# Last edge stage of a four-layer graph network: three-part remainders, receiver terms and the sum with x rerouted to TensorE, PSUM and DMA

## The diff under test

In the last edge stage alone:
- GpSimd no longer subtracts the parts. TensorE puts the sender terms R in PSUM bank 6 by an fp32 multiplication with the identity and subtracts the first and then the second part by bf16 multiplications with minus the identity (`lessb`, made once on GpSimd); ScalarE copies each remainder out as bf16.
- Only the sender terms are split. The receiver terms P stay fp32: a DMA copies them from Y to PSRC (SBUF to SBUF, 256 KB per group), TensorE transposes them, and in step 6 one fp32 matmul per graph takes the place of three bf16 ones, with PTL in fp32.
- The sum with x is made on TensorE: X times the identity in fp32 into bank 7, and the transposes of FM on top of it; ScalarE copies bank 7 to OUT, which is stored. VectorE's addition is gone.
- The places in the seven steps move: maximum with the virtual rows on VectorE from q=5 to q=0 of the next group, the sum to q=1, first remainder to q=1, second and the transposes of P to q=3, `vt` to q=5, `un` to q=6.
- ScalarE waits for the opening spread (now four bf16 multiplications with identb) only before its first seed.

```diff
@@ -158,6 +158,7 @@
+        lessb = sb("lessb", [128, 128], BF16)
...
@@ -326,10 +327,10 @@
         c = Carve()
         c(EDGES_END)
-        PARTS = [c(3 * EC // 2, BF16).rearrange("p (k w n) -> p k w n", k=3, w=2) for _ in range(2)]
-        REM = c(EC).rearrange("p (w n) -> p w n", w=2)
+        QPARTS = [c(3 * GC // 2, BF16).rearrange("p (k n) -> p k n", k=3) for _ in range(2)]
+        PSRC = [c(GC), c(GC)]
+        OUT = [c(GC), c(GC)]
         PTL = [c(N), c(N)]
-        PTLB = [c(N // 2, BF16) for _ in range(2)]
         YT = [c(GC), c(GC)]
         FM = [c(GC), c(GC)]
         PT = [c(GC), c(GC)]
...
@@ -522,6 +523,9 @@
                                  by4(X[:, k * GC:(k + 1) * GC])).then_inc(s_out, 16)
                 sp.wait_ge(s_out, 16 * G)
             with sp.Else():
+                def load_p(T, v):
+                    sp.dma_start(PSRC[v], Y[:, gsl(T)]).then_inc(s_l3["ps"], 16)
+
                 def batch3(T, v):
                     sp.dma_start(PTL[v], late[bass.ds(T, 1), :, 2 * N:3 * N].rearrange("a p n -> (a p) n"))\
                       .then_inc(s_bt[v], 16)
...
@@ -529,8 +533,8 @@
                         sp.dma_start(BD[v][q * VG:(q + 1) * VG, q * N:(q + 1) * N],
                                      late[bass.ds(T, 1), q * VG:(q + 1) * VG, N:2 * N].rearrange("a p n -> (a p) n"))\
                           .then_inc(s_bt[v], 16)
-                sp.wait_ge(s_gp, 20)
-                batch3(0, 0)
+                load_p(0, 0)
+                sp.wait_ge(s_gp, 21)
                 def loads3(m, k):
                     T, q, n = edge_step(m, k)
...
@@ -541,13 +545,17 @@
                         load_parts(T, q, u)
                         sp.wait_ge(s_l3["z"], due(n - 1))
                         sp.dma_start(OHB[u], ones_at[bass.ds(n, 1), :, :].rearrange("a p e -> (a p) e")).then_inc(s_o3[u], 16)
-                    if q == 6 and active(T + 1, G):
-                        sp.wait_ge(s_l3["un"], due(T))
-                        batch3(T + 1, 1 - v)
+                    if q == 1 and active(T + 1, G):
+                        sp.wait_ge(s_l3["ps"], T * 16 + 16)
+                        sp.sem_inc(s_passed, 1)
+                        load_p(T + 1, 1 - v)
+                    if q == 1 and active(T, G):
+                        sp.wait_ge(s_l3["un"], due(T - 1))
+                        batch3(T, v)
                     if q == 4 and active(T - 2, G):
                         sp.wait_ge(s_l3["x"], T - 1)
                         sp.dma_start(io["out"][bass.ds((T - 2) * GB, GB), :, :].rearrange("b n d -> n b d"),
-                                     by4(X[:, gsl(T - 2)])).then_inc(s_out, 16)
+                                     by4(OUT[v])).then_inc(s_out, 16)
                 edge_steps(sp, loads3, 0, 2 * STEPS)
                 sp.wait_ge(s_out, 16 * G)
             sp.drain().then_inc(s_phase, 1)
...
@@ -621,6 +629,7 @@
                     pool.wait_ge(s_ls["lparts"], due(e))
                     split(LROW[e % 4][0:NL, :], LROWQ[e % 4][0:NL, :], LPART[e % 4][0:NL, :, :], RESTP[0:NL, 1, :], min(c + 1, G) + e, s_ls["lparts"])
             pool.wait_ge(s_gp, 16)
+            nc.gpsimd.tensor_scalar(lessb[:, :], identb[:, :], -1.0, None, ALU.mult).then_inc(s_gp, 1)
             def roots(t):
                 if t % 4 == 3:
...
@@ -755,19 +764,6 @@
             with pool.Else():
                 nc.gpsimd.memset(BD[0], 0.0).then_inc(s_gp, 1)
                 nc.gpsimd.memset(BD[1], 0.0).then_inc(s_gp, 1)
-
-                def remainders(m, k):
-                    T, q, n = edge_step(m, k)
-                    v = (k // STEPS) % 2
-                    if q == 1 and active(T + 1, G):
-                        pool.wait_ge(s_l3["c1"], due(T + 2, G))
-                        pool.wait_ge(s_l3["c3"], due(T + 1, G))
-                        pool.sem_inc(s_passed, 1)
-                        nc.gpsimd.tensor_tensor(REM, YR[:, :, gsl(T + 1)], PARTS[1 - v][:, 0], ALU.subtract).then_inc(s_l3["r1"], 1)
-                    if q == 3 and active(T + 1, G):
-                        pool.wait_ge(s_l3["c2"], due(T + 2, G))
-                        nc.gpsimd.tensor_tensor(PARTS[1 - v][:, 2], REM, PARTS[1 - v][:, 1], ALU.subtract).then_inc(s_l3["c3"], 1)
-                edge_steps(pool, remainders, 7, 0)
             pool.drain().then_inc(s_phase, 1)
             pool.wait_ge(s_phase, 50)
...
@@ -1148,16 +1144,12 @@
                                                     ALU.max).then_inc(s_l3["fold"], 1)
                     T, q, n = edge_step(m, k)
                     v = (k // STEPS) % 2
-                    if q == 5 and active(T - 1, G):
-                        dve.wait_ge(s_l3["un"], T)
-                        dve.wait_ge(s_l3["fold"], T * 3)
+                    if q == 0 and active(T - 2, G):
+                        dve.wait_ge(s_l3["un"], T - 1)
+                        dve.wait_ge(s_l3["fold"], T * 3 - 3)
                         dve.wait_ge(s_l3["tr"], due(T - 2))
-                        nc.vector.tensor_tensor(FM[1 - v], YT[1 - v], bank(6), ALU.max).then_inc(s_l3["max"], 1)
-                    if q == 0 and active(T - 2, G):
-                        x = X[:, gsl(T - 2)]
-                        dve.wait_ge(s_l3["tr"], T - 1)
-                        nc.vector.tensor_tensor(x, x, bank(7), ALU.add).then_inc(s_l3["x"], 1)
-                edge_steps(dve, edges3, 0, STEPS + 1)
+                        nc.vector.tensor_tensor(FM[v], YT[v], bank(6), ALU.max).then_inc(s_l3["max"], 1)
+                edge_steps(dve, edges3, 0, 8)
             dve.drain().then_inc(s_phase, 1)
             dve.wait_ge(s_phase, 50)
...
@@ -1379,11 +1371,10 @@
             with act.If(many > 0):
                 act.nop()
             with act.Else():
-                act.wait_ge(s_l3["spread"], 1)
-
                 def edges3(m, k):
                     T, q, n = edge_step(m, k + 1)
                     if on(n) and q < 6:
+                        act.wait_ge(s_l3["spread"], 1)
                         act.wait_ge(s_l3["mul"], due(n - 1))
                         act.wait_ge(s_l3["ptc"], T + 1)
                         nc.scalar.copy(plain(bank(2 * ((k + 1) % 2), 2)),
...
@@ -1396,24 +1387,25 @@
                     v = (k // STEPS) % 2
                     if q == 0 and active(T + 1, G):
                         act.wait_ge(s_l3["z"], due(T * STEPS))
-                        nc.scalar.copy(PARTS[1 - v][:, 0], YR[:, :, gsl(T + 1)]).then_inc(s_l3["c1"], 1)
+                        nc.scalar.copy(QPARTS[1 - v][:, 0], R[:, gsl(T + 1)]).then_inc(s_l3["c1"], 1)
                     if q == 2 and active(T + 1, G):
-                        act.wait_ge(s_l3["r1"], due(T + 2, G))
-                        nc.scalar.copy(PARTS[1 - v][:, 1], REM).then_inc(s_l3["c2"], 1)
-                    if q == 5 and active(T + 1, G):
+                        act.wait_ge(s_l3["r1"], due(T * 2 + 3, G))
+                        nc.scalar.copy(QPARTS[1 - v][:, 1], bank(6)).then_inc(s_l3["c2"], 1)
+                    if q == 2 and active(T - 2, G):
+                        act.wait_ge(s_l3["tr"], T - 1)
+                        act.wait_ge(s_out, due(T * 16 - 32))
+                        nc.scalar.copy(OUT[v], bank(7)).then_inc(s_l3["x"], 1)
+                    if q == 4 and active(T + 1, G):
+                        act.wait_ge(s_l3["r1"], due(T * 2 + 4, G))
+                        nc.scalar.copy(QPARTS[1 - v][:, 2], bank(6)).then_inc(s_l3["c3"], 1)
                         act.wait_ge(s_l3["pt"], due(T + 2))
                         act.wait_ge(s_l3["seed"], due(T * 6))
                         nc.scalar.copy(PT[1 - v], bank(7)).then_inc(s_l3["ptc"], 1)
-                    if q == 4 and active(T, G):
-                        act.wait_ge(s_bt[v], G * 40 + (T - v) * 40 + 80)
-                        act.wait_ge(s_l3["z"], due((T - 1) * STEPS))
-                        nc.scalar.copy(PTLB[v], PTL[v]).then_inc(s_l3["ptl"], 1)
-                    T, q, n = edge_step(m, k)
-                    if q == 3 and active(T - 1, G):
+                    if q == 6 and active(T - 1, G):
                         act.wait_ge(s_l3["vt"], T)
                         act.wait_ge(s_l3["un"], due(T - 1))
                         nc.scalar.copy(VSN, bank(7)[:, 0:N]).then_inc(s_l3["vtc"], 1)
-                edge_steps(act, edges3, 7, STEPS)
+                edge_steps(act, edges3, 7, 10)
             act.drain().then_inc(s_phase, 1)
             act.wait_ge(s_phase, 50)
...
@@ -1709,7 +1701,7 @@
                         mm(bank(0)[:, 0:N], ones[:, :], GMQ, start=True, stop=True).then_inc(s_gl["q"], 1)
             with pe.Else():
                 for k in range(4):
-                    last = mm(bank(k), ident[:, :], AT[:, 0:GC], start=True, stop=True)
+                    last = mm(bank(k), identb[:, :], by_slot(identb[:, :], 1, 4), start=True, stop=True)
                 last.then_inc(s_l3["spread"], 1)
                 def edges3(m, k):
...
```

(64 more changed lines are left out.)

## What the kernel has to compute

```python
# before it: x += L0 (normalised adjacency); x += L1 (edge filters); x += L2 (gated messages)
h = relu(layernorm(x))
W1, W2 = W[:d], W[d:]
p = einsum('bnd,do->bno', h, W1 - W2)        # receiver terms
q = einsum('bnd,do->bno', h, W2)             # sender terms
pre = p[:, :, None, :] + q[:, None, :, :] + b
out = x + max over j of relu(pre) * adj[..., None]
```

## Where the time went without the edit

| | |
|---|---|
| measured, median of 3 | 1445.9 us (1445.71 to 1449.53) |
| profiled execution, its own time | 1450.57 us, span 1448.8 us |
| steady part of the last edge stage, 1125 to 1425 us: VectorE busy | 284.62 us |
| same: TensorE, ScalarE, GpSimd busy | 223.31, 214.53, 66.98 us |
| same: granted TensorE clock, DMA share | 1.00, 0.36 |
| in one group L1133 runs at, beside GpSimd's L769 (from 1191.22 us) | 1192.13 us, for 2.50 us |
| L1133 of step 5 in two groups that follow each other | 1180.39 and 1202.15 us |
| matmuls of one gather (L1725, 6 of 128x512 bf16) | 1.47 us |
| ScalarE copy L1389 (seed), 128x1024 f32 | 1018 ns mean |
| first mul of the stage | 1096.16 us |
| first split on GpSimd (L766, L769), one each | 2.12 us, 2.12 us |
| eight L1712 matmuls at the stage's start | 5.4 us busy, and ScalarE idle 6.49 us for them |
| last mul of the stage starts | 1436.66 us |

### Profiler output for the unedited kernel

How to read it: one execution, slowest core, us unless ns; L and a number is a source line. 1 busy time by engine, 2 the same in 40 slices (tenths; PEclk the granted TensorE clock), 3 DMA queues, 4 the chain that set the end, 5 groups by cost and what they waited for, 6 DMA issues and landing times. The chain is left out here.

```text
span 1448.8 us, 22439 instructions
## 1 busy us (share of the span) xinstructions
PE 1167.5 (81%) x5132; PEld 578.5 (40%) x5132; DVE 1092.7 (75%) x2078; ACT 898.0 (62%) x1340; POOL 758.2 (52%) x796
## 2 busy tenths in 40 slices
PE   3556465999999999999997769997666777777776
PEld 2345453333333333333332447443542333333333
DVE  5799774788888888888885766233535999999997
ACT  2344456677777777777773457332656777767674
POOL 3477664688788878888875422366222221221220
PEclk9577777999999999999998979999797999999998
DMA  8311112455444444545551000000002333333332
GB/s 225 85 47 40 54 40 97 158 175 169 173 177 163 176 176 164 179 171 166 178 170 47 0 1 1 0 0 0 1 19 64 105 109 102 104 115 95 109 111 75
DMA packets 102642, 146.30 MB, mean 101 GB/s; under 512 B 18404, under 2 KB 57512, under 8 KB 102568
## 3 DMA queue, kind: packets, MB, share of 16 engines
q1 hardware_dynamic: 99592, 140.92, 30.2%
q10 hardware_dynamic: 2976, 4.59, 1.1%
HBM read 107.29 MB, written 38.17 MB: 100 GB/s over the span
## 5 line engine op out<-in xcount | busy, mean ns | idle before, releaser
L1543 PE MATMUL PS<-WORK,WT 128*128 128x512 f32 x448 | 220.9, 616 | 0.2 <-DVE WORK L952 0.2
L1725 PE MATMUL PS<-WORK 128*128 128x512 bf16 x576 | 144.0, 387 | 85.0 <-ACT PS L1389 82.8
L952 DVE SCALAR_TENSOR_TENSOR WORK<-PS,COLB,WORK 128x1024 f32<-128x1024 f32 x112 | 143.8, 1284 | 83.3 <-PE PS L1543 82.4
L1266 ACT ACTIVATE WORK<-PS,COLB 128x1024 f32<-128x1024 f32 x112 | 124.7, 1114 | 130.2 <-PE PS L1568 130.2
L687 POOL TENSOR_TENSOR WORK<-WORK 128x512 f32<-128x512 f32 x112 | 142.1, 1269 | 88.9 <-DVE WORK L952 88.9
L1125 DVE SCALAR_TENSOR_TENSOR WORK<-PS,WORK 128x1024 f32<-128x1024 f32 x112 | 136.9, 1223 | 35.0 <-PE PS L1725 23.6
L1226 ACT ACTIVATE WORK<-X,STAT 128x128 f32<-128x128 f32 (+1 forms) x256 | 105.5, 485 | 76.7 <-DVE STAT L881 75.8
L957 DVE TENSOR_TENSOR WORK<-PS,WORK 128x1024 f32<-128x1024 f32 x112 | 137.2, 1225 | 13.1 <-PE PS L1554 1.6
L1389 ACT COPY PS<-WORK 128x1024 f32<-128x1024 f32 x96 | 97.7, 1018 | 73.9 <-DVE WORK L1125 72.3
L766 POOL TENSOR_TENSOR WORK<-YR,WORK 128x1024 f32<-128x1024 bf16 (+1 forms) x16 | 34.1, 2130 | 208.7 <-ACT WORK L1399 208.7
L1554 PE MATMUL PS<-WORK 128*128 128x512 bf16 x576 | 141.5, 382 | 0.0
(11 more groups left out here) (221 smaller groups left out, 2323.2 us busy)
## 6 DMA issues: line engine op xcount, KB each, us to landing
WORK<-neighbour_squares SPq DMA_DIRECT2D x112, 512.0 KB, 3.8
one_hots<-WORK SPq DMA_DIRECT2D x112, 256.0 KB, 2.9
WORK<-one_hots SPq DMA_DIRECT2D x112, 256.0 KB, 2.6
WORK<-adj_dram SPq DMA_DIRECT2D x32, 256.0 KB, 3.0
WORK<-neighbour_parts SPq DMA_DIRECT2D x448, 3.0 KB
out_dram<-X SPq DMA_DIRECT2D x16, 256.0 KB, 2.8
late_maps<-WORK SPq DMA_DIRECT2D x16, 192.0 KB
WORK<-late_maps SPq DMA_DIRECT2D x32, 64.0 KB, 1.9
```

What stands on the lines that cost most here:

```text
L952: nc.vector.scalar_tensor_tensor(M[w], bank(3, 2), b2c, GS, ALU.add, ALU.mult).then_inc(s_l1["prod"], 1)
L1266: nc.scalar.activation(SP[w], bank(1, 2).rearrange("p (g e) -> p g e", g=2), ACT.Exp, bias=b1c)\
L1543: last = mm(bank(3 + g), WT[:, W2, :], SP[w][:, g, :], start=True, stop=True)
L1725: last = mm(bank(2 * u + g), g4(PARTS[v][:, w, 1, :], (q // 3) * 2 + g), OHB[u][:, g * GC:(g + 1) * GC], start=False, stop=True, skip_grou ...
```

## On the chip

New time over old: 1.039, so slower.

The changed kernel takes 1503.8 us (1501.03 to 1504.58) against 1445.8 us before: 58 us slower, a ratio of 1.039 (95% interval 1.037 to 1.042). The prediction was 1410 us. The profiled execution took 1504.42 us, span 1502.3 us.

What follows compares the result with a forecast made beforehand. VectorE, busy 284.6 of 300 us, was taken to pace the last edge stage. 29 us over 15 to 16 groups, plus 8 at the start, less 1.5 at the tail, gave 35.5 us: 1410 us, range 1397 to 1426.

Steps and rivals of the forecast that it cites:

- VectorE sets the pace of the stage, 285 of 300 us busy, and its work falls by 45 us.: Last edge stage: dropping the sum with x (10.9 us) and contention in two maxima (34 us) lowers VectorE's floor 2.8 us per group.
- The pace follows VectorE's work down.: Last edge stage: net 1.8 to 2 us less per group, 29 us over 15 to 16 groups.
- Extra matmuls of 2.4 us per group on TensorE, and a gather that comes late by about 1 us at step 2.: TensorE: fp32 X and R about 0.9 us each; about 2.6 us extra at step 1, against 1.38 us idle before the gather.
- ScalarE's sum stays as it was.: ScalarE, last edge stage: its total of work was to stay unchanged; it was busy 215 of 300 us before.
- The start gains 8 us.: Stage start: two subtractions of 2.12 us and most of a 6.49 us wait for opening matmuls go, less the new chain's cost.
- The tail loses 1.5 us.: End of the stage: the fp32 sum and the copy were to cost about 1.5 us.
- The way to the other side: Last edge stage: TensorE's blocks and later finish delay seeds and gathers, over 3 us per group, about 1452 us; slower given 0.04.

## Looking back

### Why the prediction was wrong

The forecast was 1410 us, 36 us faster; the change made the kernel 58 us slower, 1503.8 us.

**The main cause of the outcome.** SyncE issues its DMAs and does its waits in program order, and the change put waits and issues in front of small loads that every step needs. At step 1 it now waits for the matmul of the virtual rows, which the change had moved late (step 6 of the step loop), then issues five loads that are needed only at step 6 or later; at step 4 the store of the output now waits for a copy that ScalarE has just been given. With the batch of five loads moved to step 3 and nothing else the kernel took 1461.8 us, and with the store moved to step 6 too it took 1444.5 us: 59 us back of the 58 us lost (from the start of the last copy ahead of the stage to the end, 54.1 us back of 53.0 us lost, by one profiled execution of each), with TensorE's waits for the small loads `neighbour_parts` and for the one-hots down from 29.2 and 14.6 us to none and 2.0 us over 330 us of the stage. No engine's work was touched in either run, and the bytes that the loads move stayed the same. Of the wait and the five issues at step 1 the issues are enough: with only ScalarE's copy of the virtual rows one step earlier SyncE waited 0.4 us in place of 16.0 us there, and TensorE still waited 29.3 us for `neighbour_parts`.

Step by step:

- *VectorE sets the pace of the stage, 285 of 300 us busy, and its work falls by 45 us.* Both right. The maxima that had been slow beside GpSimd's subtractions went from means of 1338 and 1540 ns to 1225 and 692 ns, 34.3 us less (34 forecast), and the sum with x took 10.9 us with it. A group's work on VectorE is 17.8 us, 2.7 us less than the 20.5 us of a group before.
- *The pace follows VectorE's work down.* Wrong, and this is the step that failed: a group was to take 1.8 to 2 us less, and took 25.0 us where it had taken 21.5. The forecast took it that the loads would be there, and went through the new places in the seven steps for TensorE alone; DMA does not stand in its sum at all. VectorE idled 121.0 us ahead of its muls (35.0 us before). The place at which the matmul of the virtual rows runs, the place at which SyncE waits for it, and what SyncE has to issue right behind, had to be read together; each alone looks harmless, since the five loads themselves were not late for anyone. Even with the five loads and the store moved behind the small loads the step does not hold: a group then took 21.6 us, no less than before, with TensorE busy 19.0 us of 22 and VectorE 17.8.
- *Extra matmuls of 2.4 us per group on TensorE, and a gather that comes late by about 1 us at step 2.* The matmuls that bring X and R into PSUM were priced right: 0.97 us and 0.86 us at the full clock (0.9 each forecast). The whole was a little more than forecast, with TensorE busy 16.2 us per group before and 19.0 us with the loads in time, 2.8 us in place of 2.4. The stall was under-sized. With the five loads and the store moved, so without late loads, VectorE idled 2.15 us at this place in the group shown, and leaving out the X and R matmuls from that kernel brought 19.1 us more.
- *ScalarE's sum stays as it was.* True of the sum (898.0 us busy before, 896.2 after), but the order counted. The copy of the virtual rows came behind a copy that waits for the spread, so TensorE stood 1.27 us per group ahead of the matmul of the virtual rows. With this copy one step earlier and nothing else the kernel took 1484.2 us, 19.7 us less; on top of the two moves in SyncE's program it was worth 16.6 us. The forecast did not have it.
- *The start gains 8 us.* Right: from the last copy of the stage before to the first mul 19.9 us became 11.4, 8.5 us less.
- *The tail loses 1.5 us.* Under-sized: 12.1 us became 17.5, so 5.4 us. The last two groups' sums with X and FM, 1.9 us each for either part at the lower clock, follow one another there, with nothing beside them.
- *The way to the other side: TensorE's blocks and the later finish hold up seeds and gathers by over 3 us per group, 1452 us.* The lateness of the group's finish was in it, but not the way it takes through SyncE's queue, and the size was too small: the stage lost 3.5 us per group against before where it was to gain 1.8, a difference of over 5 us.

Put right in all three orders, the change does bring something: with the five loads at step 3, the store at step 6 and the earlier copy on ScalarE the kernel took 1427.9 us, about 1.2% under the kernel before (ratio 0.988, 0.984 to 0.991). That is still 18 us above the forecast of 1410. The per-group pace there is 20.4 us for 17.8 us of work on VectorE, and 1.85 us of the idle time of the group shown stands behind TensorE's block of step 1 (the sums with X and FM and the first remainder). What makes up the rest of the 18 us stays open.

**A second loss came with the first.** TensorE's granted clock was 1.00 before from 1125 to 1425 us and 0.93 after, 0.57 over the block of step 1 shown, behind a wait of 1.86 us; there the sums of X and FM took 2.08 and 1.79 us in place of 1.12 and 1.05. With the five loads and the store moved it was 1.00 again. So a wait of 1.9 us for a load could cost 1.7 us more in the matmuls behind it, though not each did: behind a wait of 1.82 us in the next group the clock was 1.00. How much of the 58 us is the clock's was not separated, but that it is most of it does not fit these runs: with the five loads alone moved, the first-to-last-mul time fell by 32.2 of the 56.1 us lost there while the clock stayed at 0.94, and with the earlier copy alone it fell by 15.1 us at a clock of 0.91.

The Trainium skill's page "DMA: Bandwidth & Descriptors", section "Issuing engines are not separate DMA queues", says that issuing from several engines saves only the sequencer's time, usually small beside the DMA itself. The trace agrees for a single load: an issue of the five took about 0.33 us where its 16 KB took 1.6 us to land. But five stood in a row, and what waited was not their data: four of the issues took 2.01 us in SyncE's queue, ahead of loads of 3 KB. The Trainium skill's page "SBUF — State Buffer", section "Who interferes with whom", says that a VectorE instruction with two inputs in SBUF contends with a GpSimd instruction that reads SBUF. The trace agrees: the maxima, with both inputs in SBUF, took up to 2503 ns beside GpSimd's subtractions and 692 without, while the mul, which reads one input from PSUM, kept its 1224 ns in both kernels.

### What to carry to other kernels

When a step of a software pipeline is moved to another place, follow its semaphore into every queue that waits on it, SyncE's too: a queue that issues early loads should not stop for a late producer, and bulk loads with slack belong behind the small ones that the next step needs. Look at which engine waits, and for what, in the rows of idle time before judging extra work by its duration: here 59 us lay in the order of DMA issues, and beside that 19 us in two of the added matmuls. Count also the copies that another engine makes between two matmuls, since TensorE, in its program order, stands behind them: 17 to 20 us here.

### What the runs showed of the hardware

- Taking GpSimd's work away gave VectorE 34.3 us in its two maxima, and the long forms vanished entirely: 691/693/694 ns at least, in the middle and at most, where it was 691/693/2503.
- The granted clock fell in some stretches behind waits of TensorE for loads (0.57 from 1188 to 1192 us behind a wait of 1.86 us, 0.50 from 1202 to 1204 us behind one of 1.27 us) and did not fall behind another of 1.82 us (1.00 from 1214 to 1220 us). TensorE was busy 22.3 us of the 27.6 us of that group.
- Taking out the same two fp32 matmuls was worth 27.7 us between the first and the last mul behind late loads (40 us of the whole time), and 15.1 us with the loads ahead of the bulk ones (19 us of the whole time).
- In the kernel after one issue held SyncE's queue for 0.24 to 0.36 us with loads of 3 KB to 64 KB.
